# Neighbour kernel: running sum against a PSUM column of zeros, ten gathered neighbours for one row tile in four, and two matmul slots over 384 columns

## The chip, the cores and the metric

One core of one Trainium2 chip runs the whole kernel. The metric is the device time of one execution in microseconds (us); lower is better. Engines are named as in the profile: PE is TensorE, DVE is VectorE, ACT is ScalarE, POOL is GpSimd, SP is SyncE; PEld is the weight loading of PE.

## The reference, cut to what matters

The reference has two layers. The first is a graph layer over 8 batches of 1024 nodes with 128 features: for each node the first 25 neighbours in index order are taken from the adjacency matrix, and the elementwise maximum of their normalised feature rows is formed (with 0 in the maximum where a node has 25 neighbours or fewer).

```
mask = A != 0
vals, idx = top_k(where(mask, -arange(N), -inf), 25)     # the first 25 neighbours
feats = X[idx], -inf where there is no such neighbour
agg = feats.max(axis=2);  agg = where(degree <= 25, maximum(agg, 0), agg)
x = x + relu(concat([X, agg]) @ W + b)                   # X = layernorm(x)
x = x + top-2-of-16 mixture of experts on layernorm(x)
```

The second layer is a mixture of 16 experts with the two best of each token. The change touches the first layer alone.

## The kernel before, in words

**Chunks and slots.** The first layer is worked in 16 chunks k of 512 nodes, two for each batch b: the even chunk (h = 0) and the odd chunk (h = 1). A chunk has four row tiles of 128 nodes, i = 0 to 3. Of the 25 neighbours of each node, the first SG = 8 are fetched as rows from memory by indirect DMAs (the "near" ones), and the other S = 17 are drawn by matmuls, one slot s for each, s = 0 to 16. I write slot 9.16 for slot 16 of chunk 9.

**Ranks.** DVE turns each row tile of the adjacency matrix into 0 or 1 (make_member, L774), forms the running count along the row (count_members, the scan at L781), multiplies both so that a member holds its rank and a non-member 0 (rank_members, L786), and looks up the columns that hold ranks 1 to 8 (find_members, L791, a MATCH_VALUE_LOAD and a FIND_INDEX8 for each tile). A DMA transpose from SP then brings the ranks of all four tiles into rank_t: 8 blocks of 512 columns, in which tile i has columns 128i to 128i+127 of each block. The scan takes both its inputs from member in SBUF; its second operation is a maximum with member, which never changes the sum.

**Slots.** For slot s a one-hot matrix of 128 x 4096 says where the rank equals 9 + s. DVE makes 11 of 17 (make_onehot, L872), ACT makes slots 1, 4, 7, 10, 13 and 16 in two steps of two halves each (distances, L613, and finish_onehot, L621). PE multiplies it with the features, in two f16 parts: 16 matmuls of 128x512 into one of five PSUM banks (slot_product, L1282). DVE then takes the maximum of the bank and agg (take_max, L879 for slot 0, L882 for the others). One-hot matrices are made three slots ahead; five banks and five one-hot buffers go round.

**Gathers.** In each even chunk's iteration POOL issues the gathers of this chunk k (four tiles of 8 indirect DMAs, L548) and of the odd chunk k + 1, with 16 scatters of the batch before (L559) between tiles 1 and 2 of the latter. So a batch costs POOL 80 indirect DMAs. The gathers of chunk k + 1 wait for its row numbers (neighbour_rows, nb_row at L809), which DVE writes in slot 12 of chunk k; the even chunk's wait for the feature rows in memory. DVE reduces the 8 rows of each tile (near_reduce, L817, L819, L824) in slots 4, 9, 12 and 15.

**The chain to the next batch.** In odd chunks DVE computes the layer norm of the next batch (L836 to L851; the scale is written in slot 11). ACT waits for that scale in slot 12, applies it (apply1, L635), makes the distances of slot 16, turns and copies (L671, L642), and finishes the one-hot matrix of slot 16 (L621). DVE writes the low part of the features (lo_part, L856) in slot 15, after near_reduce of tile 3; the first matmul of the next batch waits for it. ln2_scale (L911 to L917) of the last batches waits for the scatters (s_sent).

**Order.** All queues are written out by hand: each engine's function slots(k, b, h, ...) lists what it does in each slot, chunk 0 and chunk 15 stand alone, and the 14 between run in a hardware loop of 7 turns, each an odd chunk and then an even one. An engine that has more to do than a slot lasts falls behind and uses up its three slots of lead. After chunk 15 comes the second layer, with 144 tiles of tokens (from about 1045 us).

## Time and profile before

| | us |
|---|---|
| runs of the kernel | 1308.45, 1308.52, 1309.14; median 1308.52 |
| the profiled execution, its own time | 1307.39 |
| its span in the profile | 1305.6 |
| busy in the span | PE 1231.9, DVE 1092.1, POOL 983.6, ACT 956.2 |

The span counts from the first to the last instruction of the program, and 1.8 us of the execution lie outside it. The profiled execution is 1.1 us below the median. Busy time of PE is modelled and overlaps from one matmul to the next; in the first layer what matters is the distance from one slot to the next.

### The profile page before, as it was taken

Reading aid. Unit: us, or ns where it says so; the run is one execution under the profiler, and the core shown is the slowest. Engines: PE = TensorE matmul, PEld = TensorE weight load, DVE = VectorE, ACT = ScalarE, POOL = GpSimd, SP = SyncE. Lnnn points to the kernel's source line nnn. Section 1 sums busy time; section 2 is a strip of 40 time slices with the busy share of each in tenths; the row PEclk is TensorE's granted clock in tenths of the full one; section 3 lists DMA queues with packets and bytes.
Section 4 is the critical chain, followed back from the end, with each engine's and each line's share of the span. In section 5 each row is a group of like instructions: output and inputs, shape, how many; then the busy total and the mean of one; then the engine's idle time right before and its main releaser. Section 6 shows DMA issues by size and latency. Waiting matters only on the chain.

```text
span 1305.6 us, 24402 instructions
## 1 busy us (share of the span) xinstructions
PE 1231.9 (94%) x6928; PEld 707.7 (54%) x6928; DVE 1092.1 (84%) x2095; ACT 956.2 (73%) x1028; POOL 983.6 (75%) x806
## 2 busy tenths in 40 slices
PE   1999999999999999999999999999999985999994
PEld 0444444445444544445444544444445475999994
DVE  7979898989898989898989898988988764556876
ACT  2696988797869786977788788978897652555553
POOL 1788787888888888888888888888878654777665
PEclk9999999999999999999999999999999997999998
DMA  8535333433333424342433343334244495335754
GB/s 230 137 76 132 90 95 88 119 105 95 93 105 105 120 70 116 104 113 76 129 97 97 91 121 88 99 89 123 56 112 127 121 167 113 94 97 176 206 159 146
DMA packets 181187, 149.35 MB, mean 114 GB/s; under 512 B 85218, under 2 KB 159332, under 8 KB 181092
## 3 DMA queue, kind: packets, MB, share of 16 engines
q1 hardware_dynamic: 146752, 92.16, 28.2%
q0 software_dynamic: 25088, 51.50, 14.2%
q10 hardware_dynamic: 9252, 4.67, 1.3%
q8 instruction: 29, 0.48, 0.2%
q14 instruction: 66, 0.54, 0.1%
HBM read 97.80 MB, written 33.67 MB: 101 GB/s over the span
## 4 chain that ended last, share of the span: by engine, by line
PE 57%; POOL 16%; issue 9%; DVE 9%; DMA 4%; SPq 3%; ACT 1%; POOLq 0%; DVEq 0%; ACTq 0%
PE slot L1282 40%; PE slot L1381 9%; POOL dispatched L559 8%; POOL near L548 8%; PE rk_ps L1390 4%; DVE onehot L872 2%; DMA xin<-in_x 1%; SPq L462 1%; DMA near<-feat,nb_row 1%; PE slot L1365 1%; SPq L461 1%; DVE agg L882 1%; DMA feat<-xs 1%; DMA onehot<-dispatched 1%; SPq L453 1%
## 5 line engine op out<-in xcount | busy, mean ns | idle before, releaser
L1282 PE MATMUL slot<-onehot,xparts 128*128 128x512 f16 x4352 | 957.8, 380 | 33.6 <-DVE onehot L872 28.0
L548 POOL DMA_INDIRECT near<-feat,nb_row x512 | 658.7, 1287 | 190.4 <-issue 152.4
L1282 PEld LDWEIGHTS slot<-onehot,xparts 128*128 128x128 f16 x4352 | 424.9, 98 | 533.3 <-issue 43.4
L621 ACT ACTIVATE onehot<-onehot,one 128x2048 f16<-128x2048 f16 x190 | 368.8, 1989 | 0.0
L613 ACT ACTIVATE onehot<-rank_t,slot_bias 128x2048 f16<-128x2048 f16 x96 | 186.7, 1992 | 86.9 <-PE slot L1282 86.9
L613 ACT ACTIVATE onehot<-shared,slot_bias 128x2048 f16<-128x2048 f16 x94 | 182.7, 1991 | 52.0 <-PE slot L1282 43.4
L559 POOL DMA_INDIRECT dispatched<-pay,pos_i x128 | 165.9, 1296 | 59.5 <-issue 38.1
L882 DVE TENSOR_TENSOR agg<-slot,agg 128x512 f32<-128x512 f32 x256 | 174.3, 681 | 31.5 <-PE slot L1282 26.8
L597 POOL DMA_INDIRECT pair_rows<-onehot x144 | 154.0, 1070 | 59.7 <-issue 48.9
L1381 PE MATMUL slot<-onehot,xs 128*128 128x128 f32 x1152 | 156.3, 279 | 6.0 <-DVE xs L1096 4.9
L781 DVE TENSOR_TENSOR_SCAN shared<-shared 128x1024 f16<-128x1024 f16 x64 | 146.7, 2292 | 2.2
L1381 PEld LDWEIGHTS slot<-onehot,xs 128*128 128x128 f32 x1152 | 141.5, 193 | 10.5 <-ACT onehot L719 5.1
L872 DVE TENSOR_SCALAR onehot<-rank_t 128x4096 f16<-128x4096 f16 x88 | 111.5, 1267 | 14.6 <-PE slot L1282 14.6
L724 ACT ACTIVATE onehot<-slot 128x256 f32<-128x256 f32 x144 | 55.2, 383 | 91.0 <-PE slot L1381 90.4
L1195 DVE TENSOR_TENSOR onehot<-slot,onehot 128x256 f32<-128x256 f32 x144 | 60.9, 423 | 63.5 <-PE rk_ps L1390 57.0
L872 DVE TENSOR_SCALAR onehot<-shared 128x4096 f16<-128x4096 f16 x88 | 110.8, 1259 | 2.2 <-DMA shared<-shared 2.1
L1390 PE MATMUL rk_ps<-adj_in,onehot 128*128 x576 | 89.2, 278 | 1.3 <-DVE onehot L1195 0.9
L1096 DVE COPY xs<-shared 128x512 f32 x144 | 62.8, 437 | 19.9 <-issue 5.1
L791 DVE FIND_INDEX8 found<-wanted,shared 128x8 uint32<-128x1024 f16 x64 | 77.9, 1219 | 0.0
L1390 PEld LDWEIGHTS rk_ps<-adj_in,onehot 128*128 128x128 f32 x576 | 76.5, 193 | 2.3 <-issue 2.2
L817 DVE TENSOR_TENSOR halves<-near 128x512 f32<-128x512 f32 x64 | 43.7, 683 | 32.3 <-DMA near<-feat,nb_row 32.3
L665 ACT ACTIVATE pay<-x,std 128x256 f32 (+1 forms) x64 | 33.2, 591 | 30.4 <-DVE std L917 30.4
(150 smaller groups left out, 792.3 us busy)
## 6 DMA issues: line engine op xcount, KB each, us to landing
adj_in<-in_adj SPq DMA_DIRECT2D x64, 512.0 KB, 4.6
onehot<-dispatched SPq DMA_DIRECT2D x144, 64.5 KB, 1.9
near<-feat,nb_row POOLq DMA_INDIRECT x512
near<-pair_rows SPq DMA_DIRECT2D x14, 512.0 KB, 4.3
dispatched<-fill SPq DMA_DIRECT2D x16, 322.5 KB
xin<-in_x SPq DMA_DIRECT2D x8, 512.0 KB
feat<-xs SPq DMA_DIRECT2D x8, 512.0 KB, 4.6
shared<-in_L_ffn_w SPq DMA_DIRECT2D x2, 2048.0 KB
```

Source lines behind the costliest of these rows:

```text
L548: pool.indirect_dma_start(out=near[:, i, c, :], out_offset=None, in_=feat[:, :], in_offset=bass.IndirectOffsetOnAxis(ap=nb_row[:, h, i, c: ...
L559: pool.indirect_dma_start(out=dispatched[:, :], out_offset=bass.IndirectOffsetOnAxis(ap=pos_i[:, c, t:t + 1].bitcast(u32), axis=0), in_=pa ...
L597: pool.indirect_dma_start(out=pair_rows[:, :], out_offset=bass.IndirectOffsetOnAxis(ap=xd[:, row_slot(j), C:C + 1].bitcast(u32), axis=0), ...
L613: act.activation(onehot[:, ring(h, s), part], rank_t[h][:, part], ACT.Abs, bias=slot_bias[:, s:s + 1]).then_inc(s_dist, 1)
L621: last = act.activation(part, part, ACT.Relu, bias=one[:, 0:1], scale=-1.0)
L781: dve.tensor_tensor_scan(running[:, i, :], member[:, i, :], member[:, i, :], 0.0, ALU.add, ALU.max)\
L791: last = dve.max_index(found[:, i, :], wanted[:, :], member[:, i, :])
L872: dve.tensor_scalar(onehot[:, ring(h, s), :], rank_t[h], float(SG + s + 1), None, ALU.is_equal)\
L882: dve.tensor_tensor(agg[:, h, :], bank[ring(h, s)][:, :], agg[:, h, :], ALU.max).then_inc(s_max, 1)
L1282: last = pe.matmul(bank[r][:, :], xparts[:, h, j, part_, :], onehot[:, r, j * CH:(j + 1) * CH], start=(j == 0 and part_ == 0), stop=(j == ...
L1381: last = pe.matmul(bank[2 + j % 2][:, c * P:(c + 1) * P], w_tile[:, j % 2, c * P:(c + 1) * P], xd_t[:, j % 2, :], start=True, stop=True)
L1390: last = pe.matmul(y_ps[j % 2][:, 0:P], hid_t[:, j % 2, c * P:(c + 1) * P], w3_sb[:, ds(e, 1), c, :].rearrange("p a o -> p (a o)"), start= ...
```

## The change

Three constants are new: XG = 2, XT = 3 (the last row tile) and SHORT = 384.

- The scan's second input is a PSUM column of zeros (nought, one column of bank rk_ps0, which the first layer doesn't use otherwise), broadcast along the row, in place of member.
- Tile 3 of each chunk gathers ranks 1 to 10: a second MATCH_VALUE_LOAD and FIND_INDEX8 with wanted_x, one more small comparison (valid), two more gathers into near_x, and one more maximum in near_reduce. POOL has 84 indirect DMAs for a batch.
- As ranks 9 and 10 of tile 3 are no longer needed from slots 0 and 1, these two slots span 384 columns: in the one-hot matrices (8 blocks of 384), the matmuls and the maximum. In slot 2 the last 128 columns are copied and the first 384 go through the maximum.

```diff
@@ -36,6 +36,9 @@
     S = NEIGH - SG
+    XG = 2
+    XT = CT - 1
+    SHORT = CH - P
...
@@ -101,12 +104,14 @@
         wanted = sb("wanted", [P, SG], f16)
-        found = sb("found", [P, CT, SG], u32)
-        valid = sb("valid", [P, CT, SG], f32)
+        wanted_x = sb("wanted_x", [P, SG], f16)
+        found = sb("found", [P, CT + 1, SG], u32)
+        valid = sb("valid", [P, CT + 1, SG], f32)
         floor = sb("floor", [P, 2, CT], f32)
-        nb_row = sb("nb_row", [P, 2, CT, SG], i32)
+        nb_row = sb("nb_row", [P, 2, CT + 1, SG], i32)
         feat_end = sb("feat_end", [P, 1], f32)
         near = sb("near", [P, CT, SG, C], f32)
+        near_x = sb("near_x", [P, XG, C], f32)
         halves = sb("halves", [P, SG // 2, C], f32)
...
@@ -327,7 +334,19 @@
-            return SG * (2 * b + h + 1)
+            return 2 * b + h + 1
+
+        def drawn(i):
+
+            return SG + XG if i == XT else SG
+
+        def columns(s):
+
+            return SHORT if s < XG else CH
+
+        def blocks_of(v, s):
+
+            return v.rearrange("p (j c) -> p j c", c=CH)[:, :, 0:columns(s)]
...
@@ -526,6 +545,7 @@
             iota(wanted[:, :], [[1, SG]], 1, 0)
+            iota(wanted_x[:, :], [[1, SG]], SG + 1, 0)
             done(pool.memset(one[:, :], 1.0))
@@ -548,6 +568,11 @@
                         in_offset=bass.IndirectOffsetOnAxis(ap=nb_row[:, h, i, c:c + 1].bitcast(u32), axis=0))\
+                        .then_inc(s_near[i], 16)
+                for c in range(drawn(i) - SG):
+                    pool.indirect_dma_start(
+                        out=near_x[:, c, :], out_offset=None, in_=feat[:, :],
+                        in_offset=bass.IndirectOffsetOnAxis(ap=nb_row[:, h, CT, c:c + 1].bitcast(u32), axis=0))\
                         .then_inc(s_near[i], 16)
@@ -610,13 +635,13 @@
                     part = slice(p * HALF_ROW, (p + 1) * HALF_ROW)
-                    act.activation(onehot[:, ring(h, s), part], rank_t[h][:, part], ACT.Abs,
+                    act.activation(blocks_of(onehot[:, ring(h, s), part], s), blocks_of(rank_t[h][:, part], s), ACT.Abs,
                                    bias=slot_bias[:, s:s + 1]).then_inc(s_dist, 1)
                 for p in range(2):
-                    part = onehot[:, ring(h, s), p * HALF_ROW:(p + 1) * HALF_ROW]
+                    part = blocks_of(onehot[:, ring(h, s), p * HALF_ROW:(p + 1) * HALF_ROW], s)
                     act.wait_ge(s_dist, 2 * act_count(k, s) + p + 1)
@@ -778,7 +803,7 @@
                     wait(dve, s_floor, k)
-                dve.tensor_tensor_scan(running[:, i, :], member[:, i, :], member[:, i, :], 0.0, ALU.add, ALU.max)\
+                dve.tensor_tensor_scan(running[:, i, :], member[:, i, :], nought.broadcast_to([P, N]), 0.0, ALU.add, ALU.max)\
                     .then_inc(s_running, 1)
@@ -789,13 +814,15 @@
                 last = dve.max_index(found[:, i, :], wanted[:, :], member[:, i, :])
-                if i == CT - 1:
+                if i == XT:
+                    last = dve.max_index(found[:, CT, :], wanted_x[:, :], member[:, i, :])
                     last.then_inc(s_top, 1)
                 degree = running[:, :, N - 1]
-                dve.tensor_tensor(valid[:, :, :], wanted[:, :].unsqueeze(1).broadcast_to([P, CT, SG]),
+                dve.tensor_scalar(valid[:, CT, :], wanted_x[:, :], degree[:, XT:XT + 1], None, ALU.is_le)
+                dve.tensor_tensor(valid[:, 0:CT, :], wanted[:, :].unsqueeze(1).broadcast_to([P, CT, SG]),
                                   degree.unsqueeze(2).broadcast_to([P, CT, SG]), ALU.is_le).then_inc(s_rows, 1)
@@ -812,12 +839,15 @@
             def near_reduce(k, b, h, i):
-                dve.wait_ge(s_near[i], 16 * gathered(b, h))
+                dve.wait_ge(s_near[i], 16 * drawn(i) * gathered(b, h))
                 wait(dve, s_red, CT * k + i)
                 dve.tensor_tensor(halves[:, :, :], near[:, i, 0:4, :], near[:, i, 4:8, :], ALU.max).then_inc(s_half, 1)
-                dve.wait_ge(s_half, HALF * (CT * k + i) + 1)
+                dve.wait_ge(s_half, (HALF * CT + 1) * k + HALF * i + 1)
                 dve.tensor_tensor(halves[:, 0:2, :], halves[:, 0:2, :], halves[:, 2:4, :], ALU.max).then_inc(s_half, 1)
-                dve.wait_ge(s_half, HALF * (CT * k + i) + 2)
+                dve.wait_ge(s_half, (HALF * CT + 1) * k + HALF * i + 2)
+                if i == XT:
+                    dve.tensor_tensor(halves[:, 0:XG, :], halves[:, 0:XG, :], near_x[:, :, :], ALU.max).then_inc(s_half, 1)
+                    dve.wait_ge(s_half, (HALF * CT + 1) * (k + 1))
                 if i == 0:
...
@@ -869,17 +900,20 @@
                 wait(dve, s_slot, S * k + s - reused_after(h, s) + 1)
-                dve.tensor_scalar(onehot[:, ring(h, s), :], rank_t[h], float(SG + s + 1), None, ALU.is_equal)\
+                dve.tensor_scalar(blocks_of(onehot[:, ring(h, s), :], s), blocks_of(rank_t[h], s), float(SG + s + 1), None, ALU.is_equal)\
                     .then_inc(s_oh, 1)
                     wait(dve, s_fin, k - 1)
-                    dve.tensor_copy(agg[:, h, :], bank[ring(h, s)][:, :]).then_inc(s_max, 1)
+                    dve.tensor_copy(agg[:, h, 0:SHORT], bank[ring(h, s)][:, 0:SHORT]).then_inc(s_max, 1)
                     return
                 dve.wait_ge(s_max, S * k + s)
-                dve.tensor_tensor(agg[:, h, :], bank[ring(h, s)][:, :], agg[:, h, :], ALU.max).then_inc(s_max, 1)
+                have = SHORT if s <= XG else CH
+                if s == XG:
+                    dve.tensor_copy(agg[:, h, SHORT:CH], bank[ring(h, s)][:, SHORT:CH])
+                dve.tensor_tensor(agg[:, h, 0:have], bank[ring(h, s)][:, 0:have], agg[:, h, 0:have], ALU.max).then_inc(s_max, 1)
@@ -1166,6 +1200,8 @@
             dve.memset(feat_end[:, :], float(FEAT + N)).then_inc(s_fe, 1)
+            dve.memset(nought, 0.0).then_inc(s_nought, 1)
+            dve.wait_ge(s_nought, 1)
             for i in range(CT):
@@ -1279,7 +1315,7 @@
                     for part_ in range(2):
-                        last = pe.matmul(bank[r][:, :], xparts[:, h, j, part_, :], onehot[:, r, j * CH:(j + 1) * CH],
+                        last = pe.matmul(bank[r][:, 0:columns(s)], xparts[:, h, j, part_, :], onehot[:, r, j * CH:j * CH + columns(s)],
                                          start=(j == 0 and part_ == 0), stop=(j == NB - 1 and part_ == 1))
```

## Rows read from the trace of the kernel before

**Rows 1.** The page: busy us, share of the span, instructions

```profile
PE 1231.9 (94%) x6928; PEld 707.7 (54%) x6928; DVE 1092.1 (84%) x2095; ACT 956.2 (73%) x1028; POOL 983.6 (75%) x806
```

**Rows 2.** Waits: engine and line, released by, us in total, times, longest

```profile
POOL near L548 <- issue: 152.4, 500, 0.3
```

**Rows 3.** Timeline of PE: start us, us, ... [idle before]; starts of batches

```profile
279.92 2.33 PE L1282 MATMUL slot<-onehot,xparts 128*128 128x512 f16 x10 [0.66 <-DVE xparts L856]
918.08 3.19 PE L1282 MATMUL slot<-onehot,xparts 128*128 128x512 f16 x14 [0.72 <-DVE xparts L856]
```

**Rows 4.** Timeline of PE around the start of chunk 10

```profile
658.45 3.62 PE L1282 MATMUL slot<-onehot,xparts 128*128 128x512 f16 x16 [0.28 <-ACT onehot L621]
662.66 3.62 PE L1282 MATMUL slot<-onehot,xparts 128*128 128x512 f16 x16 [0.59 <-DVE xparts L856]
682.59 17.43 PE L1282 MATMUL slot<-onehot,xparts 128*128 128x512 f16 x80
```

**Rows 5.** Groups by line and form: count, busy us, mean ns, idle before

```profile
L1282 PE MATMUL slot<-onehot,xparts 128*128 128x512 f16 x4352 | 957.8, 380 | 33.6 <-DVE onehot L872 28.0 <-DVE xparts L856 3.9 <-ACT onehot L621 1.7
L882 DVE TENSOR_TENSOR agg<-slot,agg 128x512 f32<-128x512 f32 x256 | 174.3, 681 | 31.5 <-PE slot L1282 26.8 <-DVE pos_i L992 2.1 <-DVE adj_in L1037 0.7
L781 DVE TENSOR_TENSOR_SCAN shared<-shared 128x1024 f16<-128x1024 f16 x64 | 146.7, 2292 | 2.2
L872 DVE TENSOR_SCALAR onehot<-rank_t 128x4096 f16<-128x4096 f16 x88 | 111.5, 1267 | 14.6 <-PE slot L1282 14.6
L791 DVE FIND_INDEX8 found<-wanted,shared 128x8 uint32<-128x1024 f16 x64 | 77.9, 1219 | 0.0
L817 DVE TENSOR_TENSOR halves<-near 128x512 f32<-128x512 f32 x64 | 43.7, 683 | 32.3 <-DMA near<-feat,nb_row 32.3
L819 DVE TENSOR_TENSOR halves<-halves 128x256 f32<-128x256 f32 x64 | 27.2, 425 | 2.2
```

**Rows 6.** Timeline of all engines around one scan, and around a maximum of PSUM

```profile
666.79 2.29 DVE L781 TENSOR_TENSOR_SCAN shared<-shared 128x1024 f16<-128x1024 f16 x1
667.27 2.56 POOL L548 DMA_INDIRECT near<-feat,nb_row  x1 [0.30 <-issue]
...
216.27 0.69 DVE L882 TENSOR_TENSOR agg<-slot,agg 128x512 f32<-128x512 f32 x1 [0.31 <-DVE pos_i L992]
216.27 0.94 POOL L548 DMA_INDIRECT near<-feat,nb_row  x1 [0.30 <-DVEq L994]
```

**Rows 7.** Timeline of POOL: a gather issued in the middle of a scan

```profile
623.70 1.96 POOL L559 DMA_INDIRECT dispatched<-pay,pos_i  x1 [0.31 <-issue]
```

**Rows 8.** Timelines of DVE and ACT in chunk 9: the chain to slot 16

```profile
602.24 1.34 DVE L872 TENSOR_SCALAR onehot<-rank_t 128x4096 f16<-128x4096 f16 x1 [2.46 <-PE slot L1282]
...
645.85 0.17 DVE L851 SCALAR_TENSOR_TENSOR std<-mv,std 128x8 f32<-128x8 f32 x1
...
646.13 3.19 ACT L635 ACTIVATE xs<-xin,std 128x128 f32<-128x128 f32 x8 [2.94 <-DVE std L851]
...
654.43 3.88 ACT L621 ACTIVATE onehot<-onehot,one 128x2048 f16<-128x2048 f16 x2
```

**Rows 9.** Timelines of DVE and POOL, chunks 10 and 11: numbers, gathers, their use

```profile
709.85 0.27 DVE L809 TENSOR_SCALAR nb_row<-valid,feat_end 128x32 int32<-128x32 f32 x1
711.16 0.94 POOL L548 DMA_INDIRECT near<-feat,nb_row  x1 [0.30 <-issue]
...
784.80 0.94 POOL L548 DMA_INDIRECT near<-feat,nb_row  x1 [0.30 <-issue]
...
787.35 0.69 DVE L817 TENSOR_TENSOR halves<-near 128x512 f32<-128x512 f32 x1 [4.32 <-DMA near<-feat,nb_row]
...
788.80 1.22 DVE L856 TENSOR_TENSOR xparts<-xs,xparts 128x1024 f16<-128x1024 f32 x1
```

**Rows 10.** Timelines of DVE and PE in the last chunk

```profile
1018.34 0.18 DVE L915 TENSOR_SCALAR pay<-pay 128x8 int32<-128x8 int32 x1 [3.43 <-POOLq L576]
1020.75 0.66 PE L1312 MATMUL fin_ps<-ident,pay 128*128 128x128 f32 x4 [2.22 <-ACT pay L665]
```

More of the change, by code:

```diff
@@ L57, in build @@
     assert SCALE * np.sqrt(C - 1) < 65504 and HALVES == 2 and SG == 8
-    assert len(ACT_SLOTS) * 2 < S and CT == 4 and ACT_SLOTS[0] < AHEAD < ACT_SLOTS[1]
+    assert XG <= SG // 4 and XG < S and len(ACT_SLOTS) * 2 < S and CT == 4 and ACT_SLOTS[0] < AHEAD < ACT_SLOTS[1]
     BIG = 3.0e38
@@ L217, in build @@
         y_ps = rk_ps
+        nought = rk_ps[0][:, 0:1]
         s_w = sem("weights_loaded")
@@ L229, in build @@
         s_ranked = sem("ranks_done")
+        s_nought = sem("nought_ready")
         s_top = sem("top_chain")
@@ L338, in build @@
         TURN_AT, LOGITP_AT, LOGITD_AT, PICK_AT, RANKP_AT, RANKD_AT, SEND_AT, MAP_AT = 6, 7, 8, (9, 10), 12, 12, 12, 14
-        N_CONST = 17
+        N_CONST = 18
         LAST = (B - 1) * NB
@@ L861, in first_act_onehot @@
                 wait(dve, s_slot, ACT_SLOTS[0] - reused_after(0, ACT_SLOTS[0]) + 1)
-                dve.tensor_scalar(onehot[:, ring(0, ACT_SLOTS[0]), :], rank_t[0], float(SG + ACT_SLOTS[0] + 1), None, ALU.is_equal)\
+                s = ACT_SLOTS[0]
+                dve.tensor_scalar(blocks_of(onehot[:, ring(0, s), :], s), blocks_of(rank_t[0], s), float(SG + ACT_SLOTS[0] + 1), None, ALU.is_equal)\
                     .then_inc(s_oha, 1)
```

## Prediction

> **What bounds the kernel now.** The busy times come first [rows 1]: PE 94% of the span, POOL only 75%. The waits correct that picture: nearly all idle time before POOL's gathers is "issue", 152.4 us in 500 pieces of at most 0.3 us [rows 2]. So POOL never rests: each indirect DMA costs its duration plus 0.30 us. From the fourth chunk on it has no other gap until the last chunks. The starts of the even chunks 4 to 14 tell the beat: (918.08 - 279.92) / 5 = 127.6 us for a batch of two chunks [rows 3]. Each of the six starts waits 0.59 to 0.72 us for lo_part, seen for chunk 10, and slot 9.16 waits 0.28 us for its one-hot matrix [rows 3, 4]. Otherwise PE runs slot after slot: (17.43 - 0.38) / 79 = 0.216 us for a matmul [rows 4, 5]. PE is thus within about 1 us of its own bound, while lo_part had to wait for the gathers: DVE idled 4.3 us before near_reduce of tile 3 [rows 9]. POOL and PE are both full, and POOL is ahead by a hair in setting the beat.
>
> **PE's part.** Two slots of 16 matmuls lose 128 of 512 columns. By 0.216 us for 512, that is 32 x 0.054 = 1.7 us for a chunk, 27.3 us for 16 chunks, if nothing else holds PE.
>
> **The scan's part.** The scan lasts 2292 ns for 1024 elements [rows 5]. What it costs POOL: the gather issued at 667.27 lasts 2.56 us and ends 0.75 us after the scan's end at 669.08; the plain gather lasts 0.94 us [rows 6]. One that meets a scan in its second half lasts 1.96 us [rows 7]. In a batch four indirect DMAs are of the first kind and four of the second: 4 x 1.62 + 4 x 1.02 = 10.5 us. Is it the second SBUF input that holds POOL? A maximum of one PSUM and one SBUF input (L882) lay over a whole gather's first 0.69 us and left it at 0.94 us [rows 6], and the new scan has just these kinds of inputs. I take the whole 10.5 us as gained; the bounds are 0 and 10.5. The Trainium skill (SBUF — State Buffer, section Who interferes with whom) says that a DVE instruction with two SBUF inputs contends with a GpSimd instruction that reads SBUF, and one with at most one SBUF input does not; by that rule, the trace agrees.
>
> Does the scan itself change? L882 (PSUM and SBUF) takes 681 ns, L817 (both SBUF) 683 ns for the same 512 elements [rows 5]; I take 0. The Trainium skill (VectorE: DVE Perf Modes, section The TRN2 errata) lists a fixed 120 cycles from PSUM against 58 from SBUF; by that each scan would be 65 ns longer, 0.26 us for a chunk. These rows do not show it. The zero column's memset stands ahead of DVE's wait for the first adjacency tile and is covered by it.
>
> **POOL's part.** Now 80 x (0.94 + 0.30) = 99.4 us plain, 10.5 us scans, and 127.6 - 109.9 = 17.7 us other delays (one-hot matrices and maxima of two SBUF inputs). After: 84 x 1.24 = 104.4, no scans, 17.7 x 84 / 80 = 18.6: 123.0 us a batch. That is 4.6 us less than now; without the scan's relief it would be 133.7.
>
> There is a tighter piece. The odd chunk's gathers wait for nb_row, which stands 47.5 us after the start of chunk 10 (709.85 + 0.27 - 662.66) [rows 4, 9]. POOL begins just then, with 48 DMAs from 711.16 to 785.74, 74.6 us, and DVE goes on at 787.35 [rows 9]. After: nb_row comes 1.7 us sooner with PE and 1.5 us later with DVE's new work, the stretch has 50 DMAs, loses four scans' 5.3 us and gains 2 x 1.45: 72.2 us. The rows land at about 47.3 + 0.3 + 72.2 + 1.6 = 121.4 us. near_reduce and lo_part then take 790.02 - 787.35 = 2.7 us, and 0.4 more for near_x: 124.5. PE will want them at about 125.1 (below). It fits by 0.6 us, an estimate with an error of about 1.5.
>
> **DVE's part.** For a chunk: a second lookup, 1.22 + 0.09 us; a small comparison, 0.1 to 0.2; a maximum like L819, 0.43 [rows 5]; a copy of 128 columns, bounded by 0 and by L819's 0.43, taken as 0.25. Saved: a quarter of one one-hot matrix (1.22 us at its shortest), 0.3, and three maxima over 128 fewer columns, 0.13 each. Net 1.4 us, 2.8 for a batch. DVE's idle time now covers it: 2.4 us at the end of even chunks (0.61 and 1.81 before L882, part of the wait in [rows 5]) and 4.3 us at the gathers [rows 9]. If one-hot matrices in 8 blocks of 384 lost their pace, at worst that of 1 us for 1024 elements, slot 0 would cost 2 us more; the bound goes into the range.
>
> **Where PE's gain is lost.** In odd chunks DVE works without a gap from 602.24 until after it wrote the norm's scale at 645.85; its wait of 2.46 us before that [rows 8] comes at the start of each turn of the hardware loop, not from work. ACT waits 2.94 us for the scale, applies it (3.19 us), and slot 16's one-hot matrix stands at 654.43 + 3.88 = 658.31; PE takes it at 658.45 after 0.28 us of idling [rows 4, 8]. Nothing in this chain gets shorter but the two maxima and slot 2, 0.15 us: the second lookup and the near_x maximum come behind L851. So PE gains 1.7 us in slots 0 and 1 and waits 1.55 longer before slots 15 and 16: an odd chunk gains 0.15 us. Even chunks have the one-hot matrices ready well ahead and gain 1.7. ScalarE's slot 1 gets shorter too, so that it keeps up.
>
> **The sum**, in the profiled execution: chunk 0: 1.7 (at its cold start more, and then DVE holds it); even chunks 2 to 14: 7 x 1.7 = 11.9; odd chunks 1 to 13: 7 x 0.15 = 1.0; lo_part's waits before chunks 4 to 14: 6 x 0.65 = 3.9; the last chunk: 1.7, and the 2.2 us that PE stood since ln2_scale had waited 3.43 us for the scatters [rows 10], which POOL now finishes sooner, by about 5 us. Total 22.4: 1307.4 - 22.4 = 1285.0, and 1308.5 - 22.4 = 1286 us on the median, which lies 1.1 us above. The second layer moves as a block: it hangs on the last chunk's counts.
>
> **The rivals.**
> (a) PE gets all of it: DVE's chain is no bound, perhaps as DVE is delayed less by POOL. Then 27.3 + 3.9 + 2.2 = 33.4: 1275 us. Against it: ACT's 2.94 us of waiting and the 0.28 us [rows 4, 8]. Chance 0.12.
> (b) POOL remains the beat: its other delays grow as gathers fall on other DVE instructions, or lo_part comes 1 to 2 us late; 6 x 1.5 = 9 us are lost: 1295 us. For it: the margin is 0.6 us. Chance 0.25.
> (c) The scan keeps holding POOL, because the lock follows the operation and not the place of its inputs. Then POOL needs 133.7 us a batch, 6.1 more than 127.6, over some 6.9 batches (five between the two starts, and nearly two more before and after) [rows 3]: + 42 less 2 at the first chunk: 1349 us, slower. It decides from less than about 4.4 of the 10.5 us freed. Against it: L882's row [rows 6]. Chance 0.06. The same section of the Trainium skill infers that generating descriptors needs only the write interface, which a two-input instruction leaves free; by that inference the scan held nothing and there is nothing to free, with the same 1349. The 2.56 us [rows 6] contradict it.
> (d) The forecast itself, 1281 to 1291: 0.52. The 0.05 left is for something unseen, half of it slower.
>
> **How the numbers follow.** Forecast 1286. Range: down to (a) with a little less, 1274; up past (b) and the pace bound, 1299; what lies outside is (c) and the unseen. A measurement of this kernel can tell some 0.2%, 2.6 us. Faster by more: 0.12 + 0.25 + 0.52, less what of (b) may fall to nothing, and 0.01: 0.88. Same: 0.04. Slower: 0.08.
>
> **What would show it.** Scans still at 2.29 us, and gathers over them at 0.94; if they stay at 2.56, (c). Odd chunks with 1.5 to 2 us of waiting on ACT before slots 15 and 16, even chunks shorter by 1.7; if the waits don't grow, (a). POOL with waits at nb_row or at the features in each batch; if all its gaps stay 0.3 us, (b). A beat of about 125.1 us. The 3.43 us in the last chunk gone. I am wrong if the beat is above 127 or below 124.

## The result, and the profile after

| | before | after |
|---|---|---|
| median of 5 runs, us | 1308.52 (1307.00 to 1309.14) | 1301.88 (1300.10 to 1302.97) |
| profiled execution, us (span) | 1307.4 (1305.6) | 1302.3 (1300.6) |
| beat, starts of chunks 4 to 14, us a batch | 127.63 | 126.97 |
| chunks 0 to 3, us | 251.9 | 248.5 |
| chunk 14; last chunk, us | 63.1; 65.4 | 62.6; 68.3 |
| end of the first layer; the rest, us | 1046.6; 259.0 | 1041.8; 258.8 |

The beat is the time from the start of one batch to the start of the next. The ratio is 0.9949, 95% interval 0.9937 to 0.9961: 6.6 us faster, where 22.4 were forecast. The measured 1301.9 lies above the range's end of 1299. In the profiled executions all but 0.2 us of the gain is in the first layer; the second moved as a block.

The page's busy times after, to be set against [rows 1]:

```profile
PE 1209.2 (93%) x6928; PEld 707.5 (54%) x6928; DVE 1107.3 (85%) x2176; ACT 931.0 (72%) x1028; POOL 940.5 (72%) x839
```

TensorE lost 22.7 us of work and GpSimd 43.1 us; DVE has 15.2 us more, 0.95 a chunk (1.4 forecast). Two engines have far less to do, and the time hardly moved. The groups by line and form after, which answer to [rows 5] (count, busy us, mean ns, idle before):

```profile
L1318 PE MATMUL slot<-onehot,xparts 128*128 128x512 f16 x3840 | 845.5, 379 | 2.5 <-ACT onehot L646 2.0 <-DVE onehot L903 0.6
...
L916 DVE TENSOR_TENSOR agg<-slot,agg 128x512 f32<-128x512 f32 x224 | 152.4, 680 | 16.7 <-PE slot L1318 12.9 <-DVE pos_i L1026 2.1 <-DVE adj_in L1071 0.7
L806 DVE TENSOR_TENSOR_SCAN shared<-shared,rk_ps 128x1024 f16<-128x1024 f16 x64 | 146.3, 2286 | 2.2
...
L1318 PE MATMUL slot<-onehot,xparts 128*128 128x384 f16 x512 | 90.3, 331 | 31.1 <-DVE onehot L903 27.6 <-DVE xparts L886 3.6
...
L844 DVE TENSOR_TENSOR halves<-near 128x512 f32<-128x512 f32 x64 | 43.6, 681 | 23.0 <-DMA near_x<-feat,nb_row 23.0
```

The scan keeps its time (2286 ns, before 2292), and the short matmuls are there (512 of them). DVE still waits 23.0 us for gathered rows before near_reduce of tile 3, 32.3 before. The waits, answering to [rows 2] (us in total, times, longest):

```profile
POOL near L568 <- issue: 151.8, 498, 0.3
...
POOL near L568 <- DVE nb_row L836: 59.8, 9, 31.3
```

The second line is the new one: apart from the first chunk's 31.3 us, GpSimd now stands at the row numbers in each batch, 3.9 us in all but the first of them. It no longer works without rest. What made room is seen around one scan, in the timeline of all engines (start us, us, what, idle before), against [rows 6]:

```profile
598.70 2.29 DVE L806 TENSOR_TENSOR_SCAN shared<-shared,rk_ps 128x1024 f16<-128x1024 f16 x1
599.18 0.94 POOL L568 DMA_INDIRECT near<-feat,nb_row  x1 [0.30 <-issue]
600.43 0.94 POOL L568 DMA_INDIRECT near<-feat,nb_row  x1 [0.30 <-issue]
```

A gather over the scan lasts 0.94 us, 2.56 before. Summed over every indirect DMA that starts within a scan, the excess over 0.94 us was 10.4 us a batch before and is 0.15 now.

**Where PE's gain went.** PE's timeline around chunks 8 to 10, and the starts of chunks 4 and 14, against [rows 3, 4]:

```profile
276.02 2.77 PE L1318 MATMUL slot<-onehot,xparts 128*128 128x384 f16 x16 [0.57 <-DVE xparts L886]
...
566.33 0.66 PE L1348 MATMUL fin_ps<-ident,pay 128*128 128x128 f32 x4 [1.00 <-ACT pay L690]
...
610.57 0.49 PE L1340 MATMUL fin_ps<-w_gnn,xs_t 128*128 128x128 f32 x2 [1.69 <-DVE agg L860]
...
652.59 3.62 PE L1318 MATMUL slot<-onehot,xparts 128*128 128x512 f16 x16 [0.28 <-ACT onehot L646]
656.85 2.45 PE L1318 MATMUL slot<-onehot,xparts 128*128 128x384 f16 x14 [0.63 <-DVE xparts L886]
...
910.86 2.77 PE L1318 MATMUL slot<-onehot,xparts 128*128 128x384 f16 x16 [0.65 <-DVE xparts L886]
```

(910.86 - 276.02) / 5 = 126.97. PE idles 3.6 us in a batch: 1.5 at agg in the odd chunk (before slot 5; 1.69 in chunk 9), 1.0 at the second norm in the even chunk (before slot 10), 0.6 at lo_part and 0.3 at the one-hot matrix, and 0.2 in small ones. Before, it idled 1.3 us, 0.9 of them at lo_part and the one-hot matrix [rows 4]. An engine that idles in four places of a batch is not likely to set its length. What does is a loop of DVE and POOL. Its corners are in the timelines of DVE and POOL, against [rows 9]:

```profile
528.23 1.22 DVE L886 TENSOR_TENSOR xparts<-xs,xparts 128x1024 f16<-128x1024 f32 x1
...
577.99 0.24 DVE L836 TENSOR_SCALAR nb_row<-valid,feat_end 128x40 int32<-128x40 f32 x1
...
579.09 1.01 POOL L568 DMA_INDIRECT near<-feat,nb_row  x1 [3.86 <-DVE nb_row L836]
...
650.80 0.94 POOL L573 DMA_INDIRECT near_x<-feat,nb_row  x1 [0.30 <-issue]
...
653.49 0.69 DVE L844 TENSOR_TENSOR halves<-near 128x512 f32<-128x512 f32 x1 [3.21 <-DMA near_x<-feat,nb_row]
...
655.40 1.22 DVE L886 TENSOR_TENSOR xparts<-xs,xparts 128x1024 f16<-128x1024 f32 x1
```

lo_part ends at 529.45. From there DVE works without a wait of 0.3 us or more until nb_row is written at 578.23, 48.8 us. POOL restarts 0.86 us later and issues 50 DMAs until 651.74. The rows have landed at 653.49, where DVE has waited 3.21 us. Then near_reduce and lo_part take 3.13 us, to 656.62. Sum: 48.8 + 75.3 + 3.1 = 127.2 for this batch; the five batches from chunk 4 to 14 give 126.8 to 127.2. Nothing in the loop is PE's.

**The last chunk** got longer. The timelines of DVE and PE, against [rows 10], and three windows of 1 us (busy us of PE, PEld, DVE, ACT, POOL, then the granted clock of TensorE, the DMA share and GB/s):

```profile
1011.49 0.17 DVE L949 TENSOR_SCALAR pay<-pay 128x8 int32<-128x8 int32 x1 [5.97 <-POOLq L601]
...
1013.89 1.11 PE L1348 MATMUL fin_ps<-ident,pay 128*128 128x128 f32 x4 [4.75 <-ACT pay L690]
1014.80 8.73 PE L1318 MATMUL slot<-onehot,xparts 128*128 128x512 f16 x32
```

```profile
1008.00:1009.00 1.00, 1.00 (x6) 0.29 (x3) 0.00 (x0) 0.00 (x0) 0.82 (x1) 1.00 0.20 66
...
1012.00:1013.00 1.00, 0.00 (x0) 0.00 (x0) 1.00 (x2) 1.00 (x3) 0.70 (x2) 0.50 0.31 66
...
1017.00:1018.00 1.00, 1.00 (x4) 0.39 (x3) 0.96 (x2) 1.00 (x2) 0.69 (x2) 0.50 0.23 57
```

The wait for the scatters grew from 3.43 to 5.97 us, and PE's from 2.22 to 4.75. In PE's idle time the granted clock went to 0.50, which is 1.2 of the 2.4 GHz, and stayed there until about 1018: 32 matmuls took 8.73 us, 7.07 in the kernel before.

### The profile page after: what moved, and what is told of

Read it like the earlier page. It is cut to its first block, busy times and chain, and to the rows that moved or that the text cites. A ratio compares the mean times of both kernels' runs of the same rounds, so it can differ in the third digit from the quotient of the medians.

```text
span 1300.6 us, 24545 instructions
## 1 busy us (share of the span) xinstructions
PE 1209.2 (93%) x6928; PEld 707.5 (54%) x6928; DVE 1107.3 (85%) x2176; ACT 931.0 (72%) x1028; POOL 940.5 (72%) x839
## 4 chain that ended last, share of the span: by engine, by line
POOL 27%; DVE 23%; issue 22%; PE 19%; DMA 4%; SPq 3%; ACT 1%; DVEq 1%; POOLq 0%; ACTq 0%
POOL near L568 16%; POOL dispatched L584 10%; PE slot L1417 9%; DVE onehot L903 6%; PE rk_ps L1426 4%; PE slot L1318 4%; DVE agg L916 4%; DVE shared L799 2%; DVE shared L811 2%; SPq L481 1%; DMA near_x<-feat,nb_row 1%; DVE halves L844 1%; PE slot L1401 1%; DMA dispatched<-pay,pos_i 1%; DVE found L816 1%
## 5 line engine op out<-in xcount | busy, mean ns | idle before, releaser
L1318 PE MATMUL slot<-onehot,xparts 128*128 128x512 f16 (+1 forms) x4352 | 931.7, 374 | 33.6 <-DVE onehot L903 28.1
L568 POOL DMA_INDIRECT near<-feat,nb_row x512 | 596.6, 1165 | 219.2 <-issue 151.8
L646 ACT ACTIVATE onehot<-onehot,one 128x2048 f16<-128x2048 f16 x190 | 356.0, 1921 | 0.0
L638 ACT ACTIVATE onehot<-rank_t,slot_bias 128x2048 f16<-128x2048 f16 (+1 forms) x96 | 179.9, 1922 | 94.7 <-PE slot L1318 94.7
L638 ACT ACTIVATE onehot<-shared,slot_bias 128x2048 f16<-128x2048 f16 (+1 forms) x94 | 176.6, 1927 | 49.5 <-PE slot L1318 41.4
L584 POOL DMA_INDIRECT dispatched<-pay,pos_i x128 | 149.2, 1166 | 59.7 <-issue 37.5
L916 DVE TENSOR_TENSOR agg<-slot,agg 128x512 f32<-128x512 f32 (+1 forms) x256 | 169.7, 663 | 16.9 <-PE slot L1318 13.0
L806 DVE TENSOR_TENSOR_SCAN shared<-shared,rk_ps 128x1024 f16<-128x1024 f16 x64 | 146.3, 2286 | 2.2
L903 DVE TENSOR_SCALAR onehot<-rank_t 128x4096 f16<-128x4096 f16 (+1 forms) x88 | 107.9, 1226 | 14.6 <-issue 14.6
L1231 DVE TENSOR_TENSOR onehot<-slot,onehot 128x256 f32<-128x256 f32 x144 | 60.8, 422 | 63.3 <-PE rk_ps L1426 56.8
L903 DVE TENSOR_SCALAR onehot<-shared 128x4096 f16<-128x4096 f16 (+1 forms) x88 | 106.7, 1212 | 2.1 <-DMA shared<-shared 2.1
L1130 DVE COPY xs<-shared 128x512 f32 x144 | 62.6, 435 | 20.2 <-issue 5.9
## 6 DMA issues: line engine op xcount, KB each, us to landing
shared<-in_L_ffn_w SPq DMA_DIRECT2D x2, 2048.0 KB, 12.5
```

What stands on the lines that cost most here:

```text
L568: pool.indirect_dma_start(out=near[:, i, c, :], out_offset=None, in_=feat[:, :], in_offset=bass.IndirectOffsetOnAxis(ap=nb_row[:, h, i, c: ...
L584: pool.indirect_dma_start(out=dispatched[:, :], out_offset=bass.IndirectOffsetOnAxis(ap=pos_i[:, c, t:t + 1].bitcast(u32), axis=0), in_=pa ...
L638: act.activation(blocks_of(onehot[:, ring(h, s), part], s), blocks_of(rank_t[h][:, part], s), ACT.Abs, bias=slot_bias[:, s:s + 1]).then_in ...
L646: last = act.activation(part, part, ACT.Relu, bias=one[:, 0:1], scale=-1.0)
L806: dve.tensor_tensor_scan(running[:, i, :], member[:, i, :], nought.broadcast_to([P, N]), 0.0, ALU.add, ALU.max)\
L903: dve.tensor_scalar(blocks_of(onehot[:, ring(h, s), :], s), blocks_of(rank_t[h], s), float(SG + s + 1), None, ALU.is_equal)\
```

## The experiments

Fifteen kernels, in four groups that each ran on one chip. The chips differ by up to 0.4% (the kernel before took 1311.0, 1314.2, 1310.8 and 1310.1 us), so each ratio is to the kernel before on the same chip, and the beat and the end of the first layer come from one profiled execution of each. Two spreads tell how much of a difference to believe. Three kernels have the same loop of DVE and POOL (the change, idle_filled and last_later); their beats are 126.97, 126.68 and 126.84 us. And the second layer, whose program is the same in all, lasted 258.8 to 263.3 us, so one profiled execution says little about the whole time.

| kernel | ratio to before, 95% | beat | last chunk | end of first layer |
|---|---|---|---|---|
| before | 1 | 127.63 | 65.4 | 1046.6 |
| the change | 0.9949 (0.9937 to 0.9961) | 126.97 | 68.3 | 1041.8 |
| scan_only | 0.9931 (0.9918 to 0.9945) | 126.81 | 64.1 | 1039.0 |
| ten_only | 1.0205 (1.0191 to 1.0219) | 131.32 | 70.0 | 1074.7 |
| zeros_in_sbuf | 1.0216 (1.0200 to 1.0232) | 131.57 | 69.9 | 1077.3 |
| pe_columns_back | 0.9986 (0.9977 to 0.9995) | 127.36 | 69.5 | 1047.0 |
| rows_at_11 | 0.9895 (0.9879 to 0.9912) | 125.59 | 67.9 | 1033.4 |
| lo_first | 0.9902 (0.9885 to 0.9918) | 126.04 | 68.8 | 1037.1 |
| rows_11_lo_first | 0.9853 (0.9836 to 0.9869) | 124.93 | 68.7 | 1030.1 |
| no_second_lookup | 0.9960 (0.9948 to 0.9973) | 127.02 | 69.0 | 1044.0 |
| no_lookup_spread | 0.9885 (0.9867 to 0.9902) | 125.63 | 68.4 | 1033.5 |
| no_near_x | 0.9838 (0.9821 to 0.9854) | 124.80 | 67.9 | 1026.6 |
| sent_early | 0.9961 (0.9946 to 0.9976) | 127.04 | 69.2 | 1043.3 |
| rows_11_lo_first_sent | 0.9907 (0.9890 to 0.9924) | 125.81 | 68.3 | 1035.0 |
| idle_filled | 0.9945 (0.9928 to 0.9961) | 126.68 | 66.2 | 1037.8 |
| last_later | 0.9941 (0.9924 to 0.9957) | 126.84 | 65.6 | 1038.5 |
| rows_11_lo_first_later | 0.9845 (0.9828 to 0.9861) | 124.83 | 65.5 | 1026.2 |

**The two halves of the change.** scan_only is the kernel before with the new scan alone; ten_only is the changed kernel with the old scan; zeros_in_sbuf is the changed kernel with its column of zeros in SBUF.

```diff
 scan_only (against before), ten_only (against after, the reverse)
-  dve.tensor_tensor_scan(running[:, i, :], member[:, i, :], member[:, i, :], 0.0, ALU.add, ALU.max)
+  dve.tensor_tensor_scan(running[:, i, :], member[:, i, :], nought.broadcast_to([P, N]), 0.0, ALU.add, ALU.max)
 zeros_in_sbuf (against after)
-  nought = rk_ps[0][:, 0:1]
+  nought = sb("nought", [P, 1], f32)[:, :]
```

> The kernel before with the scan's second input in PSUM and nothing else. Theory L (after the change the beat is a loop of DVE and POOL: lo_part, 48.8 us of DVE work to nb_row, 50 DMAs of POOL, near_reduce, lo_part; PE is not in it): here the loop takes about 47.5 + 0.9 + 69.3 + 1.7 + 2.7 = 122.1 us, so PE sets the beat at 127.0 us, without lo_part's waits, and the 2.2 us of the last chunk go: about 1302.5 us, the same as the whole change. Rival P (PE's queue sets the beat after the change too, and the columns brought their share): the scan alone brings clearly less than the whole change, about 1305 us or more.

> The whole change but for the scan, which keeps member in SBUF as its second input. Both theories expect scans to hold gathers (2.56 and 1.96 us) and POOL without a rest: 84 DMAs with the scans' 10.5 us, 133.7 us a batch, about 1345 to 1350 us. If the time stays near 1308, POOL's load was no bound.

> The whole change with the column of zeros in SBUF in place of PSUM, so that the scan has two SBUF inputs again. If the memory of the second input decides, scans hold gathers as before and the time is that of ten_only, about 1345 to 1350 us. If it was only that member was read twice, the time stays at 1302 us.

The groups of POOL in ten_only, zeros_in_sbuf and the changed kernel, one line from each (count, busy us, mean ns, idle before):

```profile
L568 POOL DMA_INDIRECT near<-feat,nb_row x512 | 646.6, 1263 | 189.2 <-issue 153.6 <-DVE nb_row L836 31.2 <-DMA feat<-xs 3.4
```

```profile
L568 POOL DMA_INDIRECT near<-feat,nb_row x512 | 648.7, 1267 | 190.4 <-issue 153.3 <-DVE nb_row L836 32.8 <-DMA feat<-xs 3.0
```

```profile
L568 POOL DMA_INDIRECT near<-feat,nb_row x512 | 596.6, 1165 | 219.2 <-issue 151.8 <-DVE nb_row L836 59.8 <-DMA feat<-xs 6.3
```

Moving the zeros to SBUF undoes the relief as fully as the old scan does: the mean gather is 1263 ns in ten_only and 1267 in zeros_in_sbuf against 1165, and the waits at nb_row shrink to the first chunk's. So it is the memory of the scan's second input that decides, not its being a separate column or the operation. In both kernels GpSimd then sets the beat (no gap of its own from the second batch on), at 131.3 to 131.6 us for 84 DMAs. The forecast of 1345 to 1350 us was too high all the same: on the kernel before's 1308.5 the two ratios are 1335 and 1337 us. Of the 2.1 to 2.4 us by which the beat misses the 133.7 taken, 1.0 to 1.3 are the scans' excess, 9.2 and 9.5 us a batch for 10.5: of the eight DMAs of a batch that start within a scan, about six do so in its second half, where four did before.

The run that says most about the change is scan_only. Its beat is that of the whole change, as was forecast for it once the loop was known, and its first layer ends 2.8 us earlier (1039.0); by their intervals the two ratios are not apart. PE's timeline in scan_only at the same place as above:

```profile
654.62 7.08 PE L1286 MATMUL slot<-onehot,xparts 128*128 128x512 f16 x32 [0.28 <-ACT onehot L623]
661.53 0.60 PE L1295 MATMUL fin_ps<-ident,xs 128*128 128x128 f32 x4
```

The wait for lo_part is gone, the batch starts inside the run of 32 matmuls, and PE's waits come to 0.35 us a batch: there PE is the bound. The ten gathers and short slots then take 3.5 us a batch from PE and return nothing, and cost 4.2 us in the last chunk.

**Is PE in the beat?** The changed kernel with the removed columns put back as spare matmuls:

```diff
 slot_product, ahead of last.then_inc(s_slot, 1)
+  if s < XG:
+      for _ in range(4):
+          pe.matmul(rk_ps[1][:, :], xparts[:, h, 0, 0, :], ..., start=True, stop=True)
```

> The whole change, and PE gets its saved columns back as idle work: in slots 0 and 1 four more matmuls of 512 columns each go to an unused PSUM bank, 4096 columns, 1.73 us for a chunk. Theory L: PE has 3.5 us of idle time in each batch and needs 3.5 more, so the beat stays near 127 us: 1301 to 1306 us. Rival P: PE's work sets the beat, 16 x 1.73 = 27 us more, about 1329 us.

These are 4 x 2 x 16 x 0.216 = 27.6 us of PE work, 3.5 a batch. The beat rose by 0.39 us, little more than the spread of 0.3: PE's waits at agg and at the second norm, 2.5 us a batch, are gone in its trace and took up most of the rest. PE's work is at most slightly in the loop of the changed kernel. The time as a whole rose by 0.37%, 4.8 us of the 27.6 (0.9986 is 1306.7 us, just above the 1306 that was the end of its forecast). In the profiled executions the first layer ends 5.2 us later: 1.9 in the five beats and 3.3 outside them, where the loop does not rule alone: at the start, in chunk 14 and in the last chunk.

**Is the loop of DVE and POOL the beat?** Three kernels shorten it by known amounts: the row numbers a slot earlier; the low part ahead of near_reduce in slot 15, so that the first matmul does not wait for the gathers' use; both.

```diff
 rows_at_11
-  COUNT_AT, FIND_AT, ROWS_AT = (0, 2, 5, 10), (1, 3, 7, 11), 12
+  COUNT_AT, FIND_AT, ROWS_AT = (0, 2, 5, 10), (1, 3, 7, 11), 11
 lo_first
+  if prep and h and s == LO_AT:
+      lo_part(b + 1)
   reduced = FIRST_REDUCED if isinstance(k, int) and k == 0 else REDUCED
   if s in reduced:
       near_reduce(k, b, h, reduced.index(s))
...
-  if prep and h and s == LO_AT:
-      lo_part(b + 1)
```

> The whole change with ROWS_AT 11 for 12: DVE writes nb_row right after the lookups of slot 11, ahead of that slot's maximum and the next one-hot matrix. Theory L: nb_row comes 0.6 + 1.2 = 1.9 us sooner in the loop, so the beat falls by up to 1.9 us, 125.1 us, and the wait for the scatters in the last chunk falls by as much: 1302 - 6 x 1.9 - 2 = about 1288 us. Rival P: DVE's and PE's work are the same, so the time is the same, 1302 us.

> The whole change with lo_part ahead of near_reduce of tile 3 in slot 15, so that DVE makes the low part while it would wait for the gathers, and PE's first matmul of a batch no longer waits for them. Theory L: the loop runs on through DVE's order and gets 1.2 us shorter: beat 125.8 us, about 1295 us. Rival P (PE's queue with its waits sets the beat): only the 0.6 us before each batch goes, about 1298 us. If DVE did not matter at all: 1302 us.

> Both orders together. Theory L: the loop is 3.1 us shorter, 123.9 us, near PE's own 123.4; other waits of PE for DVE and ACT may then come forward: beat 124 to 125 us, 1281 to 1290 us. Rival P: 1298 to 1302 us.

The beats are 125.59, 126.04 and 124.93 us (125.1, 125.8 and 124 to 125 forecast). With nb_row in slot 11 DVE's stretch from lo_part to nb_row is 47.1 us, 1.7 shorter, and the beat falls by 1.4; its time missed the 1288 us forecast (0.9895 is 1294.8 us): the beat gave 1.4 and not 1.9, and the last chunk 0.4 and not 2. Both together bring DVE's wait for the rows down to 0.78 us and PE's waits to 1.5 us at agg and 0.3 at the one-hot matrix, with even chunks at 61.4 us, PE's own work, and odd ones at 63.5. DVE's timeline in rows_11_lo_first:

```profile
646.33 0.69 DVE L844 TENSOR_TENSOR halves<-near 128x512 f32<-128x512 f32 x1 [0.78 <-DMA near_x<-feat,nb_row]
```

This is about the beat that the prediction had, 125.1, reached by taking 2 us out of the loop.

**What in DVE's work lengthened the loop?** no_second_lookup leaves out the search for ranks 9 and 10, so that their gathers fetch row 0 for every node. no_lookup_spread leaves it out too, with rows fixed but different for each node. no_near_x keeps the search and leaves out the two gathers and their maximum.

```diff
 no_second_lookup, no_lookup_spread
-  last = dve.max_index(found[:, CT, :], wanted_x[:, :], member[:, i, :])
 no_second_lookup
+  dve.memset(found[:, CT, :], 0)
 no_lookup_spread
+  iota(found[:, CT, :], [[64, SG]], 0, 4)
 no_near_x
-  return SG + XG if i == XT else SG
+  return SG
...
-  for c in range(drawn(i) - SG):
+  for c in range(0):
...
-  dve.tensor_tensor(halves[:, 0:XG, :], halves[:, 0:XG, :], near_x[:, :, :], ALU.max).then_inc(s_half, 1)
+  dve.sem_inc(s_half, 1)
```

> The whole change without the second lookup (MATCH_VALUE_LOAD and FIND_INDEX8 of wanted_x); the row numbers of ranks 9 and 10 are then those of row 0, so this part of the computation is left out, with all DMAs and maxima kept. Theory L: DVE's way to nb_row is 1.25 us shorter, the beat falls by 1.2 us and the time by about 9, to 1293 us. Rival P: DVE's work does not set the beat, 1300 to 1302 us.

> The whole change without the second lookup; the row numbers of ranks 9 and 10 of tile 3 come from a fixed table of rows spread over the batch, so this part of the computation is left out. DVE's way from lo_part to nb_row should be 1.25 us shorter, 47.6 us, as without the lookup before, but now the gathers' rows are spread as before and land after 75.2 us, not 76.6: beat 125.7 us, and the time about 8 us below the whole change's. If one common row was not what slowed the landing there, it stays 76.6 and the beat 127.

> The whole change, the lookup and the row numbers included, without the two gathers for tile 3 and their maximum (ranks 9 and 10 of tile 3 are left out of the result). The loop loses 2 x 1.45 us of POOL and 0.45 of DVE: 123.6 us, so PE with its waits for the merge (1.5) and ACT (0.3) would set the beat: 124.9 to 125.3 us, about 1290 us by the kernel before's 1308.5. If POOL's two gathers were hidden, the beat stays at 127.

no_second_lookup missed its forecast: DVE's stretch was 1.1 us shorter (1.25 expected), yet the beat stayed at 127.02. The timelines of POOL and DVE in it:

```profile
650.74 0.95 POOL L573 DMA_INDIRECT near_x<-feat,nb_row  x1 [0.30 <-DMA feat<-xs]
```

```profile
655.20 0.69 DVE L843 TENSOR_TENSOR halves<-near 128x512 f32<-128x512 f32 x1 [4.98 <-DMA near_x<-feat,nb_row]
```

From the end of the last issue, 651.69, to the first use are 3.5 us; in the changed kernel 1.7. All 128 nodes of the gather fetched the same row, and that took the gain back. With spread rows (no_lookup_spread) the distance is 1.6 to 1.8 us again up to chunk 14, and the beat 125.63, as forecast (125.7): the second lookup's 1.1 us of DVE work are in the loop at full price (1.3, which the spread of 0.3 does not tell from 1.1). no_near_x takes the two DMAs and the maximum out of the loop, and the beat is 124.8 (124.9 to 125.3 expected). There DVE waits for rows 0.1 us at most. The odd chunk with its chain is 63.4 us, as in each kernel with a beat below 126, and is what is left as the bound; no run tests that.

**The last chunk.** sent_early tells DVE that the scatters have landed after two of the eight gathers of tile 2 instead of after all; the third kernel adds it to the best version.

```diff
-  gather(k + 1, 1, 2)
+  gather(k + 1, 1, 2, range(2))
   if fin:
       pool.wait_ge(s_scat, 16 * 2 * NB * b)
       pool.sem_inc(s_sent, 1)
+  gather(k + 1, 1, 2, range(2, SG))
```

> The whole change, but POOL waits for the scatters' landing, and tells DVE, after 2 of the 8 gathers of the odd chunk's tile 2 in place of after all 8. Theory: the 6.0 us that DVE waits in the last chunk are not scatters that land late but POOL's queue, the 8 gathers between scatters and signal. Then the signal comes 6 x 1.5 = 9 us sooner, DVE's wait of 6.0 us and PE's of 4.75 us go, the last chunk falls from 68.3 to about 63.5 us, and the beat stays at 127.0. Rival: the scatters themselves land late, the wait stays above 4 us.

> Both orders of DVE and the early signal. If the parts add: beat 124.9 us and a last chunk of about 63.5 us, 5 us less than the two orders alone: ratio to the kernel before about 0.981 to 0.982.

The theory fell. DVE's wait in the last chunk stayed at 5.97 us: the signal already came when the last scatter had landed, 2.3 us after its issue, and the scatters themselves are late. It also costs: POOL stands until the landing. POOL's timelines in rows_11_lo_first_sent and in sent_early:

```profile
621.85 0.97 POOL L568 DMA_INDIRECT near<-feat,nb_row  x1 [0.30 <-issue]
624.63 1.31 POOL L568 DMA_INDIRECT near<-feat,nb_row  x1 [1.80 <-DMA dispatched<-pay,pos_i]
```

```profile
629.17 0.94 POOL L568 DMA_INDIRECT near<-feat,nb_row  x1 [1.06 <-DMA dispatched<-pay,pos_i]
```

1.8 to 2.2 us of it in a batch, after nb_row and so inside the loop; the beat is 125.81 against 124.93 without. But in sent_early POOL stands 1.1 to 1.6 us at the same place, and the beat is 127.04 against 126.97. So a pause of POOL inside the loop is not paid in full: in sent_early the durations of POOL's DMAs add up to 1.0 us a batch less (96.8 for 97.8), which gives most of the pause back.

The last three kernels ask what PE's 4.75 us and the low clock are worth. idle_filled puts 16 spare matmuls into the wait; last_later moves the second norm's steps by a slot in the last chunk; the third adds that to rows_11_lo_first.

```diff
 idle_filled, ahead of transpose_x2
+  if fin and not prep and s == X2_AT[0]:
+      for _ in range(16):
+          pe.matmul(rk_ps[1][:, :], xparts[:, h, 0, 0, :], ..., start=True, stop=True)
 last_later (and [h if prep else 2] for [h if prep else 0] where they are used)
-  SCALE2_AT, PAY_AT, X2_AT, LOGIT_AT, LOGITS_AT = (8, 10), (9, 11), (10, 13), (12, 15), (12, 16)
+  SCALE2_AT, PAY_AT, X2_AT, LOGIT_AT, LOGITS_AT = (8, 10, 9), (9, 11, 10), (10, 13, 11), (12, 15, 12), (12, 16, 13)
```

> The changed kernel, with 16 spare matmuls of 512 columns (16 x 0.216 = 3.5 us, into a free bank) ahead of the transposition that stood 4.75 us in the last chunk; they lie in that wait. Theory C: TensorE idled there and came back at its lower clock (granted 0.65 until 1020 us; 32 matmuls in 8.73 us instead of 7.07, the transpositions in 1.11 instead of 0.66), which is what makes the stretch from the transposition to the end of the layer 27.9 us, against 25.8 before. With the idle time filled the clock stays at 1.0 and that stretch is 25.8 us; the transposition still starts about 40.4 us into the chunk, since it waits for the scatters. The last chunk falls from 68.3 to about 66.2 us. Rival N: the 2.1 us come from other work that collides there (the reductions of the second layer, memory); then the stretch stays 27.9 us and the last chunk 68.3, clock or not. The beat stays at 126.9 to 127.1.

> The changed kernel, with the second norm's steps one slot later in the last chunk alone (scale in slot 9 instead of 8, the applied norm 10, transposition 11, the logits' sum in slot 13). All work is the same. If DVE, ACT and PE stand behind the scatters only because they come to this step too early, the wait of 5.97 us falls by a slot, 3.45 us, to about 2.5, PE's of 4.75 to about 1.3, the clock stays at 1.0, and the last chunk falls from 68.3 to 68.3 - 3.45 - 2.1 = 62.8 us; the time falls by about 5.5 us against the changed kernel. Rival: the same wait only moves on (the routing of the last slots, which needs the logits, or the second layer's first matmuls come later by as much): the last chunk ends at 65 us or more, or the rest of the time grows by what it gained.

> Row numbers in slot 11, the low part ahead of near_reduce of tile 3, and the second norm's steps one slot later in the last chunk. The beat stays at 124.9 us; the last chunk falls from 68.7 to about 63.3 us, and the end of the first layer from 1030.1 to about 1024.7. With 0.9853 of the kernel before without the last step, the ratio is about 0.981. If the wait only moves on, it stays at 0.985.

PE's timelines in idle_filled, last_later and rows_11_lo_first_later:

```profile
1007.10 3.62 PE L1383 MATMUL rk_ps<-xparts 128*128 128x512 f16 x16
1012.00 0.66 PE L1348 MATMUL fin_ps<-ident,pay 128*128 128x128 f32 x4 [1.28 <-ACT pay L690]
1012.49 7.07 PE L1318 MATMUL slot<-onehot,xparts 128*128 128x512 f16 x32
```

```profile
1014.12 1.04 PE L1348 MATMUL fin_ps<-ident,pay 128*128 128x128 f32 x4 [2.13 <-ACT pay L690]
1014.95 4.95 PE L1318 MATMUL slot<-onehot,xparts 128*128 128x512 f16 x16
```

```profile
1001.88 0.66 PE L1348 MATMUL fin_ps<-ident,pay 128*128 128x128 f32 x4 [2.14 <-ACT pay L690]
1002.38 3.62 PE L1318 MATMUL slot<-onehot,xparts 128*128 128x512 f16 x16
```

In idle_filled the clock stays at 1.00 from 960 to 1030 us, the 32 matmuls take 7.07 us again, and the last chunk 66.2 us, as forecast: the low clock is the consequence of the idle time, and costs 2.1 us. Three and a half microseconds of added work made the chunk 2.1 us shorter. Measured on the whole kernel that is within the intervals (0.9945 against 0.9949). The beat, forecast to stay at 126.9 to 127.1, was 126.68.

last_later came out on its rival's side, 65.6 us and not 62.8 (the rival: 65 or more), though not for the rival's reason. DVE's wait fell by only 1.3 us (to 4.69): DVE comes to the step 2.1 us later in the chunk, not 3.45, and the last scatter too is issued 0.9 us later after nb_row. PE's wait fell to 2.13 us, and the clock fell nevertheless: 0.50 from 1015 to 1017, 16 matmuls in 4.95 us. In rows_11_lo_first_later the same wait, 2.14 us, left it at 1.00. That made no difference to the chunk's end: from the transposition to the end of the layer are 24.35 and 24.29 us, since the kernel at the full clock waits 1.31 us for DVE's routing later on, and the other does not. There the last chunk is 65.5 us (63.3 expected) and the end of the layer 1026.2 (1024.7). Its ratio of 0.9845 is the lowest of the kernels that compute everything, though not apart from the 0.9853 of rows_11_lo_first; it and rows_11_lo_first are both faster than the changed kernel and the one before.

## Why the prediction was wrong, and what of it held

**Right: the mechanism and its price.** The scan's relief is 10.3 us a batch (10.5 taken), with the scan's own time unchanged. Without the wait at nb_row, 84 indirect DMAs would take 123.4 us a batch (123.0 taken), 18.9 of them other delays (18.6), and DVE's one-hot matrices kept their pace in 8 blocks of 384 (950 ns for 3072 elements, 1254 for 4096). 80 x 1.24 and 84 x 1.24 are 99.2 and 104.2, each 0.2 less than the prediction writes; its 123.0 stays the same by it. Rival (c) is out. What it described is zeros_in_sbuf: with the scan's second input in SBUF the beat is 131.6 us (133.7 taken) and the kernel 2.2% slower (3.1%). The Trainium skill (SBUF — State Buffer, section Who interferes with whom) says that a DVE instruction with two SBUF inputs contends with a GpSimd instruction reading SBUF, and one with a single SBUF input does not; this pair of kernels agrees, 1267 against 1165 ns for a gather. That section also infers that such an instruction spares the generation of descriptors; here it does not, as the same pair shows.

**Wrong: "nb_row comes 1.7 us sooner with PE and 1.5 later with DVE's new work".** This is the step that failed, in the tighter piece of POOL's part. It set nb_row's place by the start of PE's chunk and let it move with PE. But between lo_part and nb_row DVE has no idle time: 47.7 us before (from 662.43, the end of the line below, to 710.12 [rows 9]), 48.8 after. nb_row follows lo_part by DVE's own work, so PE's shorter slots can't bring it forward, and DVE's new work puts it back. nb_row ended 48.56 us after the chunk's start instead of 47.3 (+1.26). The same step stands in DVE's part: "DVE's idle time now covers it" counts 2.4 us in the even chunk and 4.3 us at the gathers, and both lie behind nb_row (the first at 718.57 and 722.51), where they cover nothing of the way to it. To the 1.26 come 0.56 us for the restart (0.86 us after a wait, 0.3 taken), 0.45 us in the stretch of 50 DMAs (72.65 for 72.2), and 0.2 in landing and rounding. lo_part is done 126.95 us after the chunk's start instead of 124.5, a miss of 2.45 with a margin of 0.6 behind it; that is the 1.9 us by which the beat (126.97 for 125.1) is too long. Rival (b) had this outcome in its second half, lo_part late by 1 to 2 us, but gave no cause for it and priced it at 9 us; it is a loop, and it comes back in every batch. The prediction's own sign of being wrong, a beat above 127, didn't quite come: it was 126.97. rows_at_11, lo_first and both together moved the beat as that loop says, and pe_columns_back shows that PE is hardly part of it.

DVE's timeline before, the end of chunk 9:

```profile
661.21 1.22 DVE L856 TENSOR_TENSOR xparts<-xs,xparts 128x1024 f16<-128x1024 f32 x1
```

**Missed: PE's waits on other engines in the odd and even chunk.** The forecast had the odd chunk gain 0.15 us and it gained 0.2, but that was luck: the wait stands before slot 5 (agg, 1.4 to 1.7 us) and not on ACT before slots 15 and 16. Even chunks gained 0.5 instead of 1.7: the 1.0 us at the second norm took most of it, and 0.2 show in no wait of the trace. The wait for lo_part, 0.65 us a batch, was to go and stayed at 0.6.

**Wrong in sign: the last chunk.** Forecast 1.7 + 2.2 = 3.9 off, measured 2.9 on. "POOL now finishes sooner, by about 5 us" failed for the same reason: the 16 scatters follow nb_row after 16 gathers. The last one was issued at 1016.0 before, 50.4 us after nb_row, and at 1009.1 after, 49.7 us after it, so only 0.7 us came from POOL. DVE comes to the step 1.7 us earlier in its chunk, and the chunk starts 1.6 us earlier after nb_row: 3.43 + 1.7 + 1.6 - 0.7 = 6.0, the 5.97 seen. PE's wait grew by 2.5 us where 2.2 were to go, which is 4.7, and the low clock added 2.1: together the 6.8 us by which this term missed. The 2.1 are shown by idle_filled; the wait's growth is read from the two traces. POOL's timelines, before and after:

```profile
1015.97 0.97 POOL L559 DMA_INDIRECT dispatched<-pay,pos_i  x1 [0.30 <-issue]
```

```profile
1009.12 0.97 POOL L584 DMA_INDIRECT dispatched<-pay,pos_i  x1 [0.30 <-issue]
```

Where the missing microseconds are, by stretches of the first layer (forecast, measured gain): start and chunks 0 to 3, 4.35 and 3.9; the five batches to chunk 14, 12.5 and 3.3; chunk 14, 1.7 and 0.5; the last chunk, 3.9 and -2.9. Sum 22.4 and 4.8. The profiled executions differ by 5.1 us and the medians by 6.6.

## What to carry to other kernels

Before pricing an engine's relief, write down the loop through which one iteration releases the next, with each engine's uninterrupted work between its corners; a time that is given "from the start of the chunk" belongs to whoever is really ahead of it in that loop. When two engines are level, test each half of a change alone: here one line (the second operand of the scan moved to PSUM) gives all of the gain, and the larger half gives nothing until the row numbers and the low part are placed anew, after which all together is worth 1.5%. (The scan alone with these two placements was not run; PE idled only 0.36 us a batch in scan_only, so its beat of 126.81 had little more to lose.) A wait that a faster engine comes to earlier grows by as much, and on TensorE it may cost the clock as well.
